# Moving the third causal mask from GpSimd to TensorE, and two small DMA issues from ScalarE to SyncE, in the causal attention stages

**Profile.** The page is one execution under the profiler, slowest core; times in us unless marked ns, Lnnn a source line. Parts: engine busy times, 40 slices in busy tenths (PEclk is TensorE's granted clock), DMA queues, the critical chain, the costliest instruction groups (busy, mean ns, idle before and its releaser), DMA issues. The chain is left out here.

```text
span 6441.2 us, 121160 instructions
## 1 busy us (share of the span) xinstructions
PE 5668.1 (88%) x38029; PEld 3515.6 (55%) x38029; DVE 4211.3 (65%) x9620; ACT 2847.4 (44%) x4602; POOL 2039.8 (32%) x2936
## 2 busy tenths in 40 slices
PE   8996999999996999879987998889988989875677
PEld 5663444444443777457754776467754556533464
DVE  6884666666664787367844786368745656577764
ACT  4553222222221555435553555445544645433344
POOL 6551000000002665156623665156620012251012
PEclk9998999999997999989998999899999999987799
DMA  4332332333334554055512554055510000000002
GB/s 132 108 104 89 97 97 96 99 95 96 96 98 108 145 150 127 6 135 149 149 49 74 147 149 112 7 154 151 150 27 4 0 3 0 5 4 0 0 2 60
DMA packets 526325, 526.98 MB, mean 82 GB/s; under 512 B 55698, under 2 KB 436705, under 8 KB 503780
## 3 DMA queue, kind: packets, MB, share of 16 engines
q1 hardware_dynamic: 517684, 517.90, 29.0%
q10 hardware_dynamic: 8320, 5.25, 0.3%
HBM read 337.88 MB, written 185.07 MB: 81 GB/s over the span
## 5 line engine op out<-in xcount | busy, mean ns | idle before, releaser
L351 DVE TENSOR_REDUCE a_mx<-a_unit 128x2 f32<-128x512 f32 (+1 forms) x1920 | 1295.1, 685 | 522.7 <-PE a_unit L537 506.6
L441 ACT ACTIVATE a_prob<-a_slot 128x1536 f32<-128x1536 f32 x640 | 929.1, 1452 | 575.6 <-PE a_slot L560 452.0
L535 PE MATMUL a_unit<-a_sk,a_sq 96*128 96x256 bf16 (+3 forms) x5120 | 758.7, 251 | 173.8 <-DMA a_sk<-a_kscratch 152.4
L1126 ACT ACTIVATE f_silu<-f_pG 128x512 f32<-128x512 f32 x528 | 315.0, 598 | 933.1 <-PE f_pG L1199 919.0
L537 PE MATMUL a_unit<-a_maskq,identb 128*128 128x256 bf16 (+1 forms) x1920 | 605.8, 316 | 0.0
L535 PEld LDWEIGHTS a_unit<-a_sk,a_sq 96*128 96x128 bf16 (+1 forms) x5120 | 373.0, 99 | 412.3 <-issue 168.5
L1068 DVE TENSOR_TENSOR f_gated<-f_spread,f_silu 128x512 f32<-128x512 f32 x512 | 354.6, 693 | 347.1 <-ACT f_silu L1126 307.0
L1178 PE MATMUL f_pO<-f_hidden,f_wd 128*128 128x512 f32 x1056 | 545.0, 598 | 13.5 <-DVE f_hidden L1070 13.3
L1199 PE MATMUL f_pG<-f_xnT,f_wg 128*128 128x512 f32 x1056 | 541.5, 594 | 0.0
L1203 PE MATMUL f_pU<-f_xnT,f_wu 128*128 128x512 f32 x1056 | 540.1, 593 | 0.0
L60 POOL TENSOR_SCALAR f_veps<-f_moments 128x4 f32<-128x4 f32 (+1 forms) x112 | 25.4, 227 | 1493.3 <-DVE f_moments L955 1031.0
(11 more groups left out here) (397 smaller groups left out, 11079.4 us busy)
## 6 DMA issues: line engine op xcount, KB each, us to landing
f_spread<-f_scratch SPq DMA_DIRECT2D x1024, 128.0 KB, 2.9
a_sq<-a_qscratch SPq DMA_DIRECT2D x128, 768.0 KB, 5.7
a_sk<-a_kscratch SPq DMA_DIRECT2D x160, 384.0 KB, 6.6
a_qscratch<-a_parts SPq DMA_DIRECT2D x288, 192.0 KB, 2.3
a_qscratch<-a_parts SPq DMA_DIRECT2D x288, 128.0 KB, 2.2
a_kscratch<-a_parts SPq DMA_DIRECT2D x160, 192.0 KB, 2.2
a_kscratch<-a_parts SPq DMA_DIRECT2D x160, 128.0 KB, 2.1
a_qscratch<-a_parts SPq DMA_DIRECT2D x288, 64.0 KB, 1.9
```

Of the source, the lines that this page charges most:

```text
L351: v.tensor_reduce(dst, src, op=ALU.max, axis=AX.X, negate=True).then_inc(red_done, 1)
L441: act.activation(prob[gr % 2][:, :], slot[:, :], ACT.Exp, scale=SCALE).then_inc(exp_done, 1)
L535: pe.matmul(bank[:, at * wide:(at + 1) * wide], q, sk[b][0:KM, gr * GH + h, 0:wide], start=(at == 0), stop=False)
L1126: act.activation(silu[c % 2][:, :], pG[c % 2][:, :], ACT.Silu).then_inc(silu_done, 1)
```

**Starting point.**

| | before |
|---|---|
| median of 3 runs | 6442.88 us (6437.57 to 6444.18) |
| profiled execution, its own time | 6442.88 us |
| span of the profile | 6441.2 us |
| PE (TensorE matmul) busy | 5668.1 us, 88% |
| DVE (VectorE) busy | 4211.3 us, 65% |
| ACT (ScalarE) busy | 2847.4 us, 44% |
| POOL (GpSimd) busy | 2039.8 us, 32% |

**Computes.**

```python
# a0: x is (32, 256, 128); 16 heads of 8
scores = jnp.einsum('bhqd,bhkd->bhqk', q * scale, k)
causal_bias = jnp.where(jnp.tril(jnp.ones((slen, slen), dtype=bool)), 0.0, -jnp.inf).astype(x.dtype)
attn = jax.nn.softmax(scores + causal_bias, axis=-1)
out = jnp.einsum('bhqk,bhkd->bhqd', attn, v)
...
# a1, in each of 4 layers
scores = jnp.einsum('bhqd,bhkd->bhqk', q, k)
rel = jnp.einsum('bhqd,ld->bhql', q + u[None, :, None, :], r)
scores = (scores + _rel_shift(rel, S, S)) * HEAD_DIM ** (-0.5)
scores = jnp.where(mask[None, None], NEG, scores)
p = jax.nn.softmax(scores, axis=-1)
ctx = jnp.einsum('bhqk,bhkd->bhqd', p, v).transpose(0, 2, 1, 3).reshape(B, S, D_MODEL)
return ctx @ Wo.T + bo
```

**Patch.** The number of groups masked on GpSimd, `SELECTED`, goes from 3 to 2: the call `causal(2)` goes, and `scores(2)` gets the three mask products that `scores(3)` has. The write of `mT` to DRAM and the read of it into `sq` are issued by SyncE instead of ScalarE. In SyncE's step the write stands first, ahead of the reads of the stacked operands, and the read of `mT` stands behind those reads. ScalarE loses the two issues and their waits.

```diff
--- before.py
+++ after.py
@@ -246,6 +246,10 @@
 
                 def step(i, j):
                     n = i * 4 + j
+                    if is_seq(n + 1):
+                        b = (j + 1) % 4
+                        sp.wait_ge(mT_done, n + 2)
+                        sp.dma_start(mscratch[b], mT[:, :]).then_inc(mrow_out[b], 16)
                     if is_seq(n + 3):
                         b = (j + 3) % 4
                         sp.wait_ge(wrote[b], used(i, j, 3, 16 * WRITES))
@@ -256,6 +260,14 @@
                                      qscratch[b].rearrange("s (r h) t -> (s r) h t", h=HEADS)).then_inc(stack[b], 16)
                         sp.dma_start(sk[b][AT_K:AT_K + 48, :, :],
                                      kscratch[b].rearrange("s (r h) t -> (s r) h t", h=HEADS)).then_inc(stack[b], 16)
+                    if is_seq(n + 1):
+                        b = (j + 1) % 4
+                        sp.wait_ge(mrow_out[b], used(i, j, 1, 16))
+                        if is_seq(n - 3):
+                            sp.sem_inc(aside, 1)
+                            sp.wait_ge(s_pe, (n - 2) * GROUPS)
+                        sp.dma_start(sq[b][AT_MAX:KS, :, :], mscratch[b].rearrange("(c h) t -> c h t", h=HEADS)
+                                     ).then_inc(mrow_in[b], 16)
                     if is_seq(n + 4):
                         b, p = j % 4, parts[j % 2]
                         sp.wait_ge(parts_done, n + 5)
@@ -311,7 +323,6 @@
                         g.wait_ge(stats_done, n + 6)
                         ln_rstd(g, chain, moments, veps, mhalf, rstd, eps, rstd_done, apart)
                     causal(1)
-                    causal(2)
                     if rel and once(n, -5):
                         g.wait_ge(w_qk, W_QK)
                         g.tensor_tensor(b12s[:, :], b12[:, 0:2], b12[:, 2:4], op=ALU.add).then_inc(b12_done, 1)
@@ -472,9 +483,6 @@
                         if is_seq(n):
                             act.wait_ge(mrow_out[j % 4], used(i, j, 0, 16))
                         act.activation(mT[:, :], ring[0][:, 0:P].bitcast(BF16)[0:32, :], ACT.Copy).then_inc(mT_done, 1)
-                        b = (j + 1) % 4
-                        act.wait_ge(mT_done, n + 2)
-                        act.dma_start(mscratch[b], mT[:, :]).then_inc(mrow_out[b], 16)
                     exps(1)
                     if is_seq(n + 4):
                         act.wait_ge(qk_pe, n + 5)
@@ -483,13 +491,6 @@
                         act.activation(f32s[:, 0, :], ring[1][:, 0:SEQ], ACT.Identity, bias=bqk[:, 0:1])
                         act.activation(f32s[:, KC, :], ring[1][:, SEQ:2 * SEQ], ACT.Identity, bias=bqk[:, 1:2]
                                        ).then_inc(qk_taken, 1)
-                    if is_seq(n + 1):
-                        b = (j + 1) % 4
-                        act.wait_ge(mrow_out[b], used(i, j, 1, 16))
-                        if is_seq(n - 3):
-                            act.wait_ge(s_pe, (n - 2) * GROUPS)
-                        act.dma_start(sq[b][AT_MAX:KS, :, :], mscratch[b].rearrange("(c h) t -> c h t", h=HEADS)
-                                      ).then_inc(mrow_in[b], 16)
                     exps(2)
                     if is_seq(n - 1):
                         act.wait_ge(ct_pe, n)
@@ -2531,7 +2532,7 @@
         step(n // 2, n % 2)
 
 
-SELECTED = 3
+SELECTED = 2
 
 
 def is_block(m):
```

**Estimate beforehand.** It took TensorE's own length and the two-step loop (projection, split, write, read, maxima) as bounds. Masks about 45 us plus the read's 50 us, less some 10 us, gave 6528 us; it predicted 6522 us, range 6470 to 6580.

**After the run.** The edit cost 1.1% of the run time.

The kernel after takes 6517.18 us (median of 4 runs, 6506.85 to 6525.96) against 6443.53 us for the kernel before (4 runs, 6437.57 to 6445.53) measured beside it: 73.7 us more, a ratio of 1.0112 with a 95% interval of 1.0096 to 1.0129. It is slower.

A forecast was written before the change was run, and what follows sets the result against it.

The forecast's parts named there:

- The masks: Attention steps on TensorE: masked scores take 0.44 us more per step, 35 to 70 us over 160 steps, taken as about 45 us.
- a loop over two steps: Attention steps: projection, split, write, read, maxima spans two steps and lies on the path beside TensorE's own length.
- the second case: Attention steps bounded by the two-step loop: masks lengthen each by half of 0.44 us, 0.22 us.
- GpSimd's selects worth nothing: GpSimd loses two selects per step, but its next work in a1 waits for VectorE, so nothing starts earlier.
- The strongest way to the other side: a1: split starts 1.2 us earlier, steps gain 0.6 less 0.22 us, about 6394 us; chance of faster by over 0.2%: 0.10.
- The read behind the stacked operands: a1: the moved read queues behind 1.15 MB of stack reads, lands near 3058.7 us; scores(0) wanted it at 3056.54.
- 50 us for this read: Steady steps of a1: about 1 us on a two-step loop, 0.5 us per step over some 104 steps.
- 10 us back in the last steps: Last steps: shorter waits of values take some 10 us off the 95 us sum.

**Why the prediction was right, and where two terms were off.**

The kernel became slower by 73.7 us (6443.5 to 6517.2 us). Forecast was 6522 us, 79.1 us more than the first median of 6442.88 us. The main cause is the mask products that TensorE gained in the third of four groups of scores: with them alone the kernel took 6492.3 us, 47 us more than the 6445.4 us of the kernel before. The second cause is the small read of the row maxima (`mT`) into `sq`, which SyncE now issues behind the large reads of the stacked operands `sq` and `sk`: with both DMA issues moved and no mask changed the kernel took 6464.4 us, 19 us more, and with the read alone put back on ScalarE the kernel after fell from 6517.2 to 6481.5 us, 36 us less. The two parts timed alone add up to 66 us; the two together made 73.7 us, within what their intervals leave open (1.0074 x 1.0026 = 1.0100, against 1.0096 to 1.0129). The change acts in a0, a causal attention of one layer, and in a1, one of four layers. In the traces the four layers of a1, from the first to the last keys read of each, grew by 32.0 us with the masks alone, by 25.7 us with the two issues alone and by 56.2 us with both.

- **The masks, forecast at about 45 us: held.** The products cost TensorE 0.44 us per step, read from scores with and without masks (1.11 and 0.67 us); after the change the third group takes 1.11 us too. Over 160 steps that is 70 us, and 47 us were measured. Part of the difference went into waits that TensorE had anyway: its wait for the stacked operands fell from 152.4 to 136.9 us. The forecast had two cases, 0.44 us for a step that TensorE's own length sets and 0.22 us for one that is set by a loop over two steps, and did not say which stage is which. With the masks alone a step grew by 0.20 us in a0 (31 intervals between keys reads, 460.3 to 466.6 us) and by 0.26 us in a1 (124 intervals, 1984.4 to 2016.4 us). Both lie near the second case; why a0, where TensorE did not wait for the stacked operands at all between 200 and 420 us of the trace, did not grow by 0.44 us is not shown.
- **GpSimd's selects worth nothing: held.** The selects are GpSimd's two instructions that masked this group before. With the masks added and the selects kept, the kernel took 6491.1 us, 1.2 us from the 6492.3 us with the selects gone. Without them GpSimd's wait for VectorE before its next operation is 573.0 us over 128 steps instead of 133.5 us. The strongest way to the other side was a split of the queries and keys on GpSimd that starts 1.2 us earlier, and a kernel at 6394 us. It failed at this point: the operation ahead of the split waited for VectorE, with or without the selects.
- **The read behind the stacked operands: the mechanism held, its size was too large.** Forecast was that the read, on the queue that carries 1.15 MB of reads ahead of it, would land a few tenths behind them and make the first group of scores wait. It does: issued 0.6 us after the keys read, it let the scores start at 3072.96 us, about 0.4 us after the keys were in, and TensorE waited 102.1 us for it in all. Issued on ScalarE's queue at nearly the same moment as the large reads, it held up the scores in no steady step, and 23.2 us in all at the starts of the four layers. The Trainium skill, "DMA: Bandwidth & Descriptors", section "Queues, rings and completion order", says that SyncE and ScalarE each have their own ring on the same 16 DMA engines and that on each of them descriptors are consumed in ring order, though a later one may finish its write before an earlier one. The trace agrees with the order, as the read was usable about 0.4 us after the keys; what the queue gives apart from the earlier place of the issue is not shown.
- **The term that was mis-sized is 50 us for this read.** Both issues moved cost 19 us alone, and 27 us on top of the masks (73.7 less 47). The forecast charged 0.5 us to each of 104 steady steps of a1; with the issues alone the steps of a1 grew by 0.21 us (1984.4 to 2010.1 us over 124 intervals). The new wait mostly took the place of the old one: with the issues alone TensorE waited 121.8 us for the read and 56.8 us for the stacked operands, 178.6 us against 152.4 us before, so 26 us more. Why the loop over two steps did not grow by the full 1 us of the forecast is not shown.
- **10 us back in the last steps from shorter waits of values (the products of the probabilities with the values, which no longer wait for the selects): not seen.** Dropping the selects made the kernel 1.2 us slower, not faster, which is within the spread of the runs.
- **Nearness of the time: in part luck.** The read was charged some 23 us more than the 27 us that it cost on top of the masks. Most of that was taken back by the 10 us that did not come and by 6 us without a stated reason, as the terms of the forecast add up to 6528 us and 6522 us was put down.

What stays open: putting only the write of `mT` on SyncE gave 6481.5 us with the masks in place, against 6492.3 us with it on ScalarE. The intervals, 1.0040 to 1.0079 and 1.0053 to 1.0094, overlap; the one trace of each has the layers of a1 at 2002.3 and 2016.4 us, which points to a gain and does not prove it. The 12 us that the profiled execution of the kernel after lost behind the last attention layer lie nearly all in unchanged code, and their cause is not shown either. The last 550 us of it ran at a mean granted clock of 0.86 against 0.87 before.

**What to carry to other kernels.**

Before work is moved off an engine, look at what ended the wait before its next operation: GpSimd waited for VectorE every time, so the 205 us of selects that went became idle time, while the engine that took the work over paid for it in program order. A small transfer that is wanted early should not be issued behind large ones that are wanted later: here that cost 36 us. Look for the consumer that comes first in program order. When a new wait appears at one place, subtract what it took from the wait behind it before pricing it: 102 us of new wait came with 97 us less of the old.

**What the runs showed of the hardware.**

The issuing engine and the place of the issue changed when a 16 KB read was usable. Issued on SyncE's queue behind 1.15 MB of reads, it was usable 6.4 to 6.7 us after its issue at the first scores of the four layers, and TensorE waited 102.1 us in all for it. Issued on ScalarE's queue within 0.4 us of the same reads, it was usable after 5.4 to 5.9 us at the same places; the wait was 23.2 us in all and the kernel 36 us faster. So even on a queue of its own the small read took more than 5 us beside the large ones. It did not come quite free to them: over the whole trace the 768 KB queries reads took a median of 5.9 us to land and the 384 KB keys reads 6.7 us, against 5.7 and 6.6 us in the kernel after. In the kernel before, where the small read was also on ScalarE's queue but was issued 1.0 and 2.4 us ahead of them in two steady steps, they were 5.7 and 6.6 us too. That is one trace of each.
